# Tables of the 16-head attention stages made under the last routed item, and one weight unit of the dense stage held back

**Profile.** How to read it: one execution, slowest core, us unless ns; L and a number is a source line. 1 busy time by engine, 2 the same in 40 slices (tenths; PEclk the granted TensorE clock), 3 DMA queues, 4 the chain that set the end, 5 groups by cost and what they waited for, 6 DMA issues and landing times.

```text
span 2088.3 us, 33806 instructions
## 1 busy us (share of the span) xinstructions
PE 1940.0 (93%) x10989; PEld 1649.6 (79%) x10989; DVE 1452.1 (70%) x2464; ACT 1052.0 (50%) x1901; POOL 716.2 (34%) x732
## 2 busy tenths in 40 slices
PE   7789996998999999999999999999898995998993
PEld 4579995886888888888888888888668994887993
DVE  4947775778777777777777777777754665665664
ACT  5238883445455554555545555455334772442771
POOL 3012332345434434543543443452002321331331
PEclk9989998999999999999999999999989997997997
DMA  3045662000010000000000000040104433003554
GB/s 119 4 141 189 199 191 93 2 1 31 16 30 30 15 30 30 24 21 30 30 15 30 30 15 30 30 136 26 43 28 145 153 109 97 1 1 96 158 155 134
DMA packets 113573, 138.87 MB, mean 66 GB/s; under 512 B 15332, under 2 KB 101606, under 8 KB 113504
## 3 DMA queue, kind: packets, MB, share of 16 engines
q1 hardware_dynamic: 105952, 121.70, 18.6%
q0 software_dynamic: 7552, 16.24, 2.6%
HBM read 117.22 MB, written 24.90 MB: 68 GB/s over the span
## 4 chain that ended last, share of the span: by engine, by line
PE 81%; DVE 9%; ACT 4%; issue 3%; DMA 2%; SPq 0%; POOL 0%; ACTq 0%; DVEq 0%; POOLq 0%
PE ps L664 43%; PE ps L914 10%; PE ps L915 10%; PE ps L916 10%; PE ps L671 3%; PE ps L843 1%; ACT ps L1482 1%; DVE bn L1577 1%; ACT wsplit L1456 1%; DVE xs L1664 1%; DVE wsplit L2037 1%; PE ps L1114 1%; PE ps L1073 1%; DVE h_lo L2018 1%; ACT h_hi L1486 1%
## 5 line engine op out<-in xcount | busy, mean ns | idle before, releaser
L664 PE MATMUL ps<-h_hi,wsplit 128*128 128x512 f32 (+3 forms) x2016 | 589.0, 350 | 1.8 <-DVE xT L1807 1.3
L664 PEld LDWEIGHTS ps<-h_hi,wsplit 128*128 128x128 f32 x2016 | 366.9, 188 | 48.2 <-DVE xT L1807 1.8
L664 PE MATMUL ps<-h_lo,wsplit 128*128 128x512 f32 (+3 forms) x1008 | 352.2, 349 | 0.0
L552 POOL TENSOR_TENSOR wsplit<-wraw,zero 128x256 fp32r<-128x256 f32 (+2 forms) x160 | 151.7, 964 | 501.4 <-PE ps L916 411.5
L1379 ACT ACTIVATE lnx<-ps 128x512 f32<-128x512 f32 x384 | 229.0, 597 | 106.5 <-PE ps L916 64.0
L664 PE MATMUL ps<-xTh,wsplit 128*128 128x256 f32 (+2 forms) x992 | 254.7, 311 | 8.2 <-DVE h_lo L2018 4.3
L1807 DVE TENSOR_TENSOR xT<-xT,ps 128x1024 f32<-128x1024 f32 x124 | 151.5, 1221 | 121.8 <-PE ps L664 121.8
L1388 ACT ACTIVATE h_act<-h_act 128x512 f32<-128x512 f32 x192 | 120.8, 629 | 210.0 <-DVE h_act L1785 209.7
L1392 ACT ACTIVATE h_hi<-ps 128x512 fp32r<-128x512 f32 x256 | 152.5, 596 | 146.6 <-PE ps L664 145.3
L2018 DVE TENSOR_TENSOR h_lo<-ps,h_hi 128x256 fp32r<-128x256 f32 (+2 forms) x248 | 117.7, 475 | 151.1 <-ACT h_hi L1486 150.0
L1794 DVE TENSOR_TENSOR ps<-h_act,ps 128x512 f32<-128x512 f32 x256 | 177.6, 694 | 45.4 <-PE ps L916 30.9
(11 more groups left out here) (283 smaller groups left out, 3775.2 us busy)
## 6 DMA issues: line engine op xcount, KB each, us to landing
wraw<-in_L_w SPq DMA_DIRECT2D x124, 512.0 KB, 3.6
wraw<-in_L_ffn_Wg SPq DMA_DIRECT2D x32, 256.0 KB, 2.7
wraw<-in_L_ffn_Wu SPq DMA_DIRECT2D x32, 256.0 KB, 3.1
wraw<-in_L_ffn_Wd SPq DMA_DIRECT2D x32, 256.0 KB, 3.6
x_tok<-lnx SPq DMA_DIRECT2D x12, 512.0 KB, 3.9
lnx<-y_tok SPq DMA_DIRECT2D x12, 512.0 KB, 6.3
y_tok<-lnx SPq DMA_DIRECT2D x3, 2048.0 KB, 13.8
wat<-in_attn SPq DMA_DIRECT2D x16, 256.0 KB, 5.0
```

Source lines behind the costliest of these rows:

```text
L552: return pool.tensor_tensor(out_, in_, zero[:, :].to_broadcast(shape), ALU.add)
L664: return pe.matmul(out_, lhsT, rhs, start=start, stop=stop)
```

**Starting point.**

- time, median of 3 runs: 2086.86 us (2084.29 to 2091.95)
- the profiled execution: 2090.12 us, its span 2088.3 us
- TensorE matmul busy: 1940.0 us, 93%
- VectorE busy: 1452.1 us, 70%
- ScalarE busy: 1052.0 us, 50%
- GpSimd busy: 716.2 us, 34%
- mean granted TensorE clock: 0.963

**Reference program.**

```
x = x + tanh(g_xattn[0]) * L0_xattn(layernorm(x), ctx)        # linear attention
x = x + tanh(g_ffn[0])   * L0_ffn(layernorm(x))               # routed, top 1
x = x + tanh(g_xattn[1]) * L1_xattn(layernorm(x), ctx, mask)  # 16 heads
x = x + tanh(g_ffn[1])   * L1_ffn(layernorm(x))               # dense: sum over 8 experts
x = x + tanh(g_xattn[2]) * L2_xattn(layernorm(x), ctx, mask)
x = x + tanh(g_ffn[2])   * L2_ffn(layernorm(x))               # routed, top 1, capacity
x = x + tanh(g_xattn[3]) * L3_xattn(layernorm(x), ctx, mask)  # 16 heads
x = x + tanh(g_ffn[3])   * L3_ffn(layernorm(x))               # routed, top 2, capacity

# 16 heads (L1, L3):
q, k, v = split(query @ Wq + bq), split(ctx @ Wk + bk), split(ctx @ Wv + bv)
out = softmax(where(mask, q @ k.T / 4, low)) @ v;  return merge(out) @ Wo + bo
# dense (L1_ffn): acc += (silu(x @ Wg[e]) * (x @ Wu[e])) @ Wd[e]
```

**Modification.** The tables of a 16-head stage move out of GpSimd's part of that stage into the routed stage ahead, between its last two scatters; the doubled context is copied last, once the last item's up products are done. TensorE and VectorE wait for the counts of the new order. In the dense stage GpSimd starts its second weight unit when nine low parts of the tokens are written (seven of the first token half, two of the second) instead of when all tokens are transposed.

```diff
-            def mha(layer, m, n):
-
+            def tables(layer, m):
+                name = f"ffn{layer - 1}"
+                pool.memset(vblk[:, :, :, :], 0.0).then_inc(m_tab, 1)
+                pool.wait_ge(m_tab, 5 * m + 1)
+                for r in range(2):
+                    pool.memset(vblk[r * S2:(r + 1) * S2, :, :, 2 * HD + r:2 * HD + r + 1], 1.0).then_inc(m_tab, 1)
+                pool.wait_ge(m_tab, 5 * m + 3)
+                pool.wait_ge(in_bias, bias_at[layer])
+                pool.tensor_scalar(brow[:, 2, :], brow[:, 1, :], gates[:, layer:layer + 1], None, ALU.mult).then_inc(m_bo, 1)
+                pool.wait_ge(f_up, CHUNKS[name] + COUNTS[name][2])
                 for r in range(2):
                     pool.tensor_copy(ctxD[:, :, :, r, :], ctxT[:, :, :].rearrange("p k (b s) -> p k b s", b=B)).then_inc(m_tab, 1)
-                pool.memset(vblk[:, :, :, :], 0.0).then_inc(m_tab, 1)
-                pool.wait_ge(m_tab, 5 * m + 3)
-                for r in range(2):
-                    pool.memset(vblk[r * S2:(r + 1) * S2, :, :, 2 * HD + r:2 * HD + r + 1], 1.0).then_inc(m_tab, 1)
-                pool.wait_ge(m_tab, 5 * m + 5)
-                pool.wait_ge(in_bias, bias_at[layer])
-                pool.tensor_scalar(brow[:, 2, :], brow[:, 1, :], gates[:, layer:layer + 1], None, ALU.mult).then_inc(m_bo, 1)
+
+            def mha(layer, m, n):
                 pool.wait_ge(m_bo, (NT + 1) * m + 1)
...
                 unit(0, 0, start=True)
-                pool.wait_ge(tr_done, NG * (n + 1))
+                pool.wait_ge(p_xlo, 9)
                 unit(1, 1, start=True)
...
                         scatter(e - 1)
                     if low:
                         lower(e + 1, 3)
+                if f"attn{layer + 1}" in N:
+                    tables(layer + 1, layer // 2)
                 scatter(items - 1)
...
                 pe.wait_ge(in_wat, 64 * WAT[layer])
-                pe.wait_ge(m_tab, 5 * m + 2)
+                pe.wait_ge(m_tab, 5 * (m + 1))
...
                 dve.wait_ge(m_kv, m + 1)
-                dve.wait_ge(m_tab, 5 * m + 3)
+                dve.wait_ge(m_tab, 5 * m + 1)
```

**Forecast.** TensorE's work was taken to bound most of the kernel, with the change acting at three stage boundaries where it waits. 4.0 + 0 + 5.0 - 0.5 = 8.5 us off 2086.9 gave 2078.4 us, range 2071 to 2085.

**Outcome.** Faster: a run takes 0.55% less time than it did.

The changed kernel took 2076.68 us, median of 9 runs (2069.24 to 2081.41), against 2086.86 us for the kernel before, median of 9 (2079.36 to 2092.25). The ratio is 0.9945, 95% interval 0.9923 to 0.9967: 11.5 us faster by the ratio, between 7 and 16. The profiled execution took 2080.73 us, its span 2078.9 us, 9.4 us less than before.

A forecast was written before the change was run, and what follows sets the result against it.

The forecast's parts named there:

- both places: Handover to the first 16-head stage, 4.0 us, and start of the dense stage, 5.0 us less 0.5 us: where gains were forecast.
- the three outcomes it named: Whole kernel: faster by over 0.5% 0.34, within 0.5% 0.62, slower by over 0.5% 0.04.
- The term of the handover: First 16-head stage: tables made earlier let projections and the row additions behind them start about 4.0 us earlier.
- the term of the dense stage: Dense stage's start: holding back GpSimd's second weight unit gives 5 us together, less 0.5 us of contention.
- The condition it set: First 16-head stage: the 4.0 us gain holds provided the fetched rows have landed by 352.6.
- Second handover: Second 16-head stage: projections move ahead, but VectorE still waits until 1758.97 for the mask's transfer; counted 0.
- the early products: Dense stage, early in the first group: about 1.5 us come back with the unit held.
- TensorE's 3.62 us wait for VectorE: Dense stage, before the product at 511.13: this wait nearly goes, 3.6 us.
- contention moved elsewhere: Dense stage: the held unit runs beside the remaining low halves, near 504 to 521; 0.5 us taken back.
- nothing for the clock: Dense stage: TensorE's clock was left out of the sum.
- The delayed unit: Dense stage: GpSimd's held second unit runs near 504 to 521, is needed only near 524; no stall counted.
- The strongest way to the other side: Delayed unit late for its first product, tables delay the last scatter: 8.5 us gain becomes 3 us loss, 2090 us.

**Why the prediction was right, and where its terms were off.**

The prediction was 2078.4 us, a gain of 8.5 us; the measured ratio of 0.9945 is a gain of 11.5 us. Direction, range and both places were right. The likeliest of the three outcomes it named, a change within 0.5%, had 0.62; the measured 0.55% lies just past it, in the outcome that had 0.34. The term of the handover was too small and left out TensorE's clock; the term of the dense stage came near because its misses partly cancel.

**The main cause.** Two stretches in which TensorE waits became shorter, one in each of two stages, and both did because GpSimd's work was moved. Making the tables ahead of the routed stage's last scatter, not behind it, shortened the handover from the routed stage to the first 16-head stage from 14.56 to 8.63 us; with that part alone the kernel took 2080.1 us against 2084.7 us (ratio 0.9966). Holding back GpSimd's second weight unit shortened the start of the dense stage from 48.8 to 43.3 us, 4.9 us of it from the held unit; with that line alone the kernel took 2081.5 us against the same 2084.7 us (ratio 0.9974). Within their intervals the two add up to the whole: 7 and 5.4 us against 11.5 us.

**First handover: mechanism right, size off.** The prediction counted 4.0 us for an earlier start of the key and value projections. The start moved by 4.5 us. What it missed is that the projections themselves got shorter: after 4.86 us of idling they ran at a granted clock of 0.53 and took 5.3 us, after 0.40 us they ran at 1.00 and took 2.9 us. Small filler products in the old wait, with nothing else changed, brought 2.5 us by themselves, where the whole change won 5.9 us. The condition it set, that the fetched rows must have landed when its 4.0 us are won (10.5 us after VectorE's last copy), held: they were there 8.6 us after it. They bound only the gain beyond that: VectorE waited 1.00 us for them, without which the gain would be 6.9 us. 4.5 + 2.4 - 1.0 is 5.9 us.

**The last scatter was not delayed.** GpSimd finished the tables at 343.60, and the scatter waited for VectorE's copy, not for GpSimd; it started 1.21 us after that copy's start, as it did in the kernel before (343.27 - 342.07 = 1.20 us).

**Second handover: right, with a small loss.** The prediction gave it nothing because the mask's transfer ends the wait, and it gained nothing: VectorE's wait for that transfer grew from 2.52 to 11.32 us. The wait even ends about 0.6 us later, counted from the last copy: the prediction held that the mask's transfer does not move, but it is issued behind the fetch of the rows, and that came 0.6 us later.

**Dense stage: mechanism right, three of its sizes off.** The prediction took 1.5 us for the early products, 3.5 us for TensorE's 3.62 us wait for VectorE late in the first product group, 0.5 us off for contention moved elsewhere, and nothing for the clock. Measured: 3.5 us, 3.3 us, 2.45 us off, and 1.2 us for matmuls that had run at the low clock after that wait (granted clock 0.62) and no longer do (1.00). Of the 3.5 us only 2.9 us lie behind the point where GpSimd's second unit used to start. The other 0.6 us come from TensorE's transposes ahead of it, which ran at a granted clock of 0.71 before and 1.00 after; the held unit cannot have done that, and it is luck of the two traces as far as the runs show. The sum came out near (5.5 against 4.5 us, or 4.9 without that share) because the misses partly cancel. The delayed unit was in time, as foreseen: GpSimd finished it at 513.5 and TensorE never waited for it.

**Why the operations slow each other.** VectorE's subtraction of 128 x 512 with both operands in SBUF, the engines' working memory, took 0.68 us without GpSimd beside it and up to 2.82 us beside it, in a run where GpSimd's second unit was freed once the first token half's seven low parts were written, while one of the same size that reads one operand from PSUM, the memory that TensorE writes, stayed at 0.67 to 0.70 us in the same traces with GpSimd busy. The Trainium skill, "SBUF — State Buffer", section "SBUF: two separate sides", states that VectorE and GpSimd share a port pair which one instruction holds to its end, and names a VectorE operation with two SBUF inputs, beside a GpSimd operation that reads SBUF, among those that need it; the trace agrees, the 2.82 us standing beside a GpSimd operation of 2.67 us that reads SBUF.

**The strongest way to the other side did not come.** A late unit and a late scatter were to make 2090 us; neither happened.

**What to carry to other kernels.**

A table that waits on nothing of the stage it serves belongs in the gap before the last transfer of the stage ahead, where its engine waits anyway; count, beside the earlier start, what the engine behind it gains by not idling before it. When two engines contend, hold the one with slack until the other has finished the operations on TensorE's path, all of them: freeing it after the first token half's seven low parts, ahead of the second half's four sums and first two low parts, lost 4.8 of the 4.9 us that the longer hold wins. Before counting a gain at a handover, look for the transfer that may end the same wait: here the mask's did at one of the two places, and the fetched rows took 1 us at the other.

**What the runs showed of the hardware that was not expected.**

The issue of an indirect scatter took half as long again with VectorE's work beside it. At the second handover the third scatter issue took 1.50 us instead of 0.98 us, with VectorE's `kblk` products running through all of its first 1.2 us; the fetch behind it was then issued 1738.82 - 1732.30 = 6.52 us after the last copy, against 1748.00 - 1742.05 = 5.95 us before. The traces of the kernel with the tables alone moved and of the one with its second weight unit freed after seven low parts show the same, 1.49 and 1.50 us, and in the three traces in which the `kblk` products come later it is 0.98 us. So the early blocks seem to have cost about 0.6 us on the path of the scatter. That VectorE's products are the cause is inferred from where they lie: no run removed them, and the second scatter issue, which runs beside the start of the same products, stayed at 0.98 us.

TensorE's clock over the 32 transposes at the start of the dense stage differed from trace to trace at the same idle time before them: 0.69 to 0.71 in three traces and 1.00 in two, all after 2.1 us of idling (a sixth had 1.00 after 0.73 us). The three low ones are those without the held unit, but the unit acts only behind the transposes, so no run shows why they split this way.

The profiled execution with the tables alone had a span of 2071.8 us, less than the full change's 2078.9 us, though its median is higher. Part of the difference lies in the third attention stage, which neither part touches: the mean granted clock of one stretch there was 0.90, where the traces of before and of the full change have 0.76.

```profile
1523.00:1540.00 17.00, 15.18 (x123) 12.21 (x121) 8.81 (x13) 2.93 (x7) 0.00 (x0) 0.90 0.00 1
```

```profile
1519.00:1540.00 21.00, 19.93 (x132) 15.72 (x131) 10.28 (x17) 3.53 (x9) 0.00 (x0) 0.76 0.00 1
```

The first line is of the tables alone, the second of the full change. From TensorE's `wqkv` products to the ranking products of the routed stage it was 1573.20 - 1509.98 = 63.2 us in one and 1573.38 - 1504.76 = 68.6 us in the other. Such a swing is as large as either part of this change, so effects of 5 us are to be read from stretches between fixed points of the traces, and from medians of many runs, not from one span.
